# Column-table pieces built and loaded between the last row tables, next x sent one chunk at a time

## The edit

The pieces of the column tables are built between the last row tables: (1, 0) ahead of row step 6, (0, 1) ahead of row step 7, (1, 1) last. Each is saved, and its table loaded, as soon as it is there; only the first half of the layer-1 table, whose place holds the pieces, waits for all saves. The six early chunks of the next x are each sent after the one before has landed, for every tile. Three factor loads of the second set of rows move from between tile 0's stores to ahead of them.

```diff
--- before.py
+++ after.py
@@ -118,8 +118,9 @@
         "dve": [("first", 0), ("piece", (0, 0))] + [
             ("rows", (0, layer, r)) for r in by_vector for layer in range(LAYERS)],
         "pool": [("first", 1)] + [
-            ("rows", (0, layer, r)) for r in range(STEPS) if r not in by_vector for layer in range(LAYERS)] + [
-            ("piece", piece) for piece in pieces[1:]] + [
+            ("rows", (0, layer, r)) for r in (1, 2, 4, 5) for layer in range(LAYERS)] + [
+            ("piece", (1, 0))] + [("rows", (0, layer, 6)) for layer in range(LAYERS)] + [
+            ("piece", (0, 1))] + [("rows", (0, layer, 7)) for layer in range(LAYERS)] + [("piece", (1, 1))] + [
             ("rows", (s, layer, r)) for s in range(1, LANE_SETS) for r in range(STEPS) for layer in range(LAYERS)],
     }
 
@@ -338,7 +339,7 @@
         def load_columns(eng, tile, ph, part, lo, hi):
             layer, bl = LAYER[ph], TILES[tile][1]
             eng.wait_ge(saved[pieces.index((layer, bl))], 32)
-            if (tile, ph) == (0, "k1"):
+            if (tile, ph, part) == (0, "k1", 0):
                 for n in range(len(pieces)):
                     eng.wait_ge(saved[n], 32)
             some = columns[layer, bl].rearrange("h m f -> (h m) f")[:, lo * STEP * M:hi * STEP * M]
@@ -354,7 +355,10 @@
                 return of[first:first + CHUNK_PAIRS, :, 0, :, :, :].rearrange(
                     "a h (p s) t w -> s (h p) a (t w)", s=LANE_SETS)[lanes]
 
-            def load_x(tile, c):
+            def load_x(tile, c, behind=None):
+
+                if behind is not None:
+                    sp.wait_ge(x_loaded[tile % 2][behind], tile // 2 * 16 + 16)
                 if tile:
                     shift = (base_of(tile) - base_of(tile - 1)) // CHUNK_PAIRS
                     if 0 <= c + shift < CHUNKS:
@@ -423,30 +427,51 @@
 
             free = CHUNKS - SHARED_PAIRS // CHUNK_PAIRS
             own_items = len(items["pool"]) - STEPS * LAYERS
-            row_items = {0: (range(9, own_items), range(own_items, own_items + 3)),
-                         1: (range(own_items + 3, own_items + 11), range(own_items + 11, len(items["pool"])))}
+            paced_items = {1: range(own_items + 11, len(items["pool"]))}
             for tile in range(len(TILES)):
-                if tile and new_table(tile):
-                    wait_phase_spread(sp, tile - 1, "k1")
-                    load_table(tile, "k1")
                 coming = list(columns_order(tile + 1))
-                sent = 0
-                for i in row_items.get(tile, (range(0),))[0]:
-                    load_factors(sp, "pool", i)
-                    if i % 2 and sent < free:
-                        load_x(tile + 1, coming[sent])
-                        sent += 1
-                if tile < LAST:
-                    for n in range(sent, free):
-                        load_x(tile + 1, coming[n])
-                    if tile == 0:
-                        for n in range(1, len(pieces)):
-                            save(sp, n)
+                if tile == 0:
+                    load_factors(sp, "pool", 9)
+                    load_x(1, coming[0])
+                    load_factors(sp, "pool", 10)
+                    load_factors(sp, "pool", 11)
+                    load_x(1, coming[1], coming[0])
+                    load_factors(sp, "pool", 12)
+                    save(sp, 1)
+                    load_x(1, coming[2], coming[1])
+                    load_columns(sp, 0, "k1", 1, STEPS // 2, STEPS)
+                    load_factors(sp, "pool", 13)
+                    load_x(1, coming[3], coming[2])
+                    load_factors(sp, "pool", 14)
+                    load_factors(sp, "pool", 15)
+                    save(sp, 2)
+                    load_x(1, coming[4], coming[3])
+                    wait_phase_spread(sp, tile, "k0")
+                    load_table(1, "k0")
+                    load_factors(sp, "pool", 16)
+                    load_factors(sp, "pool", 17)
+                    load_x(1, coming[5], coming[4])
+                    save(sp, 3)
+                    load_columns(sp, 0, "k1", 0, 0, STEPS // 2)
+                    load_factors(sp, "pool", 18)
+                elif tile < LAST:
+                    if new_table(tile):
+                        wait_phase_spread(sp, tile - 1, "k1")
                         load_table(tile, "k1")
+                    for n in range(free):
+                        if tile == 1:
+                            load_factors(sp, "pool", own_items + 3 + n)
+                        load_x(tile + 1, coming[n], coming[n - 1] if n else None)
+                    if tile == 1:
+                        load_factors(sp, "pool", own_items + 9)
+                        load_factors(sp, "pool", own_items + 10)
                     if new_table(tile + 1):
                         wait_phase_spread(sp, tile, "k0")
                         load_table(tile + 1, "k0")
-                paced = list(row_items.get(tile, ((), range(0)))[1])
+                elif new_table(tile):
+                    wait_phase_spread(sp, tile - 1, "k1")
+                    load_table(tile, "k1")
+                paced = list(paced_items.get(tile, ()))
                 leaving = [block_of(tile, "k1", n) // CHUNK_GROUPS for n in range(0, GROUPS, CHUNK_GROUPS)]
                 for n, c in enumerate(leaving):
                     store(tile, c)
```

## What the kernel has to compute

```python
wI = w + eye(16)
ret = einsum('BGMTS,GMN->BGNTS', x, wI)
hq = einsum('BGMTS,BTGIM->BGITS', x, qw1)          # I = 2
ret = ret + einsum('BGITS,BTGIM->BGMTS', hq, qw2)  # rows
hk = einsum('BGMTS,BSGIM->BGITS', x, kw1)
ret = ret + einsum('BGITS,BSGIM->BGMTS', hk, kw2)  # columns
ret = ret + x * qdd(t) + x * kdd(s)
```

## Baseline

| | us |
|---|---|
| median of 3 runs | 431.11 |
| lowest and highest | 429.41, 449.18 |
| profiled execution, its own time | 429.51 |
| its span (slowest core) | 427.4 |
| spans of the 8 cores | 416.3 to 427.4 |

### Profiler output for the unedited kernel

The page is one execution under the profiler, slowest core; times in us unless marked ns, Lnnn a source line. Parts: engine busy times, 40 slices in busy tenths (PEclk is TensorE's granted clock), DMA queues, the critical chain, the costliest instruction groups (busy, mean ns, idle before and its releaser), DMA issues.

```text
span 427.4 us, 18302 instructions; the slowest of 8 cores (416.3 to 427.4 us)
## 1 busy us (share of the span) xinstructions
PE 328.2 (77%) x8248; PEld 315.0 (74%) x8248; DVE 262.1 (61%) x355; ACT 243.7 (57%) x510; POOL 126.1 (29%) x162
## 2 busy tenths in 40 slices
PE   8719799871958769579875758689986577999992
PEld 8609799760958659578775748689976576999992
DVE  3409959742555547678465446658675546795772
ACT  1123568753655536678784444748984644898430
POOL 1664888840020006588733361000000000000000
PEclk9967999986897889999998789979999989899998
DMA  7999955656299997745299997940199995001998
GB/s 163 277 276 286 279 139 114 144 183 198 56 252 294 309 316 174 251 133 156 80 269 296 294 324 212 249 150 5 46 273 302 312 309 150 5 5 23 265 261 245
DMA packets 82733, 86.28 MB, mean 202 GB/s; under 512 B 10464, under 2 KB 77024, under 8 KB 82656
## 3 DMA queue, kind: packets, MB, share of 16 engines
q1 hardware_dynamic: 81040, 83.78, 68.1%
q10 hardware_dynamic: 1616, 1.34, 1.3%
HBM read 50.50 MB, written 34.60 MB: 199 GB/s over the span
## 4 chain that ended last, share of the span: by engine, by line
PE 45%; DMA 23%; POOL 11%; issue 9%; SPq 8%; DVE 3%; POOLq 0%
PE prod L592 45%; DMA outer<-x_tiles 9%; DMA out_tiles<-outer 6%; DMA pool_factors<-q_factors 5%; POOL pool_factors L289 3%; SPq L317 2%; POOL pool_factors L291 2%; SPq L379 2%; SPq L367 2%; DMA k_table<-columns 2%; POOL pool_factors L293 2%; POOL q_table L305 2%; DVE outer L513 2%; POOL pool_factors L298 2%; DVE ring_own L483 1%
## 5 line engine op out<-in xcount | busy, mean ns | idle before, releaser
L592 PE MATMUL prod<-outer,ring_own 64*64 64x128 f32 x4096 | 272.6, 288 | 43.5 <-issue 27.5
L592 PE MATMUL prod<-inner,ring_swap 64*64 64x128 f32 x4096 | 269.4, 287 | 46.4 <-DMA outer<-x_tiles 21.6
L592 PEld LDWEIGHTS prod<-inner,ring_swap 64*64 64x64 f32 x4096 | 256.5, 187 | 55.7 <-issue 49.1
L592 PEld LDWEIGHTS prod<-outer,ring_own 64*64 64x64 f32 x4096 | 258.1, 187 | 47.3 <-issue 30.1
L513 DVE TENSOR_TENSOR outer<-prod,outer 128x512 f32<-128x512 f32 x128 | 86.6, 689 | 85.3 <-PE prod L592 78.8
L544 ACT ACTIVATE inner<-prod 128x512 f32<-128x512 f32 x128 | 74.0, 596 | 103.3 <-PE prod L592 95.9
L513 DVE TENSOR_TENSOR inner<-prod,inner 128x512 f32<-128x512 f32 x128 | 84.4, 686 | 37.4 <-PE prod L592 35.2
L544 ACT ACTIVATE outer<-prod 128x512 f32<-128x512 f32 x128 | 71.3, 592 | 51.1 <-PE prod L592 50.3
L529 ACT ACTIVATE ring_swap<-k_table,same_e 128x256 f32<-128x256 f32 x128 | 54.4, 498 | 14.6 <-PE prod L592 10.8
L289 POOL TENSOR_TENSOR pool_factors<-pool_factors 128x512 f32<-128x512 f32 x32 | 34.5, 1079 | 83.2 <-DMA pool_factors<-q_factors 72.5
L529 ACT ACTIVATE ring_swap<-q_table,same_e 128x256 f32<-128x256 f32 x124 | 52.7, 499 | 0.0
(11 more groups left out here) (21 smaller groups left out, 18.9 us busy)
## 6 DMA issues: line engine op xcount, KB each, us to landing
outer<-x_tiles SPq DMA_DIRECT2D x64, 512.0 KB, 8.5
out_tiles<-outer SPq DMA_DIRECT2D x128, 256.0 KB, 5.3
pool_factors<-q_factors SPq DMA_DIRECT2D x28, 280.0 KB, 8.3
k_table<-columns SPq DMA_DIRECT2D x10, 512.0 KB, 7.9
outer<-q_factors SPq DMA_DIRECT2D x4, 280.0 KB, 13.1
pool_factors<-k_factors SPq DMA_DIRECT2D x3, 280.0 KB, 4.6
columns<-k_table SPq DMA_DIRECT2D x6, 128.0 KB, 4.5
k_table<-columns ACTq DMA_DIRECT2D x1, 512.0 KB, 10.8
```

The source lines that it names most:

```text
L592: last = pe.matmul(prod[there * HALF:(there + 1) * HALF, bank(*group), j, :], ring[stream][rows, at % RINGS, :, :, one - first_matrix(tile ...
```

## Timing with the edit

The kernel now needs 3.0% less time.

| | before | after |
|---|---|---|
| median, us | 433.61 (5 runs; 429.41 to 449.18) | 420.72 (5 runs; 419.44 to 427.20) |
| profiled execution, its own time | 429.51 | 420.11 |
| its span (slowest core) | 427.4 | 418.0 |

The ratio after to before is 0.9704, with a 95% interval of 0.9639 to 0.9770: 12.7 us of 430, clearly faster. Some executions run longer, often with the cores of one die at a lower clock: the ratios leave them out, the medians count them, and the profiled executions of the kernel after (cores 4 to 7 some 4 us behind cores 0 to 3), factors_back, tables_early and rows_late are among them. The phase lengths are means of all eight cores, and only what repeats from kernel to kernel is built on.

The account below looks back on a forecast made before the run. The prediction held the kernel bound by its transfers, not matmuls, where the change acts. Gains of 9.4 + 1.3 + 5 less 3 gave 12.7 us off about 430.5: 418 us, range 409 to 426.

Parts of the forecast that it names:

- Removed: 9.4 us of wait, on the path since the stores follow it.: End of tile 0's row phase: VectorE's wait for a column table goes, saving 9.4 us ahead of tile 0's stores.
- the 91 foreseen: Tile 0's row phase: with piece (0, 1) built earlier, its save and table load end near 91 us, ahead of need.
- the row tables that are now built later: The last row tables come up to 11 us later, by estimate still before their spreads.
- about 2.5 us by their bytes, half counted: Stretch of tile 0's stores at 290 GB/s: three 280 KB factor loads leave it, counted as 1.3 us gained.
- I count 5 of these 9.4 us: Holes of 3.62 and 5.79 us after x chunks sent together: sending x in rows thins the bursts, 5 us gained.
- 3 us back: Tile 3's table load moves behind five landings, to about 290 us, landing about 297, wanted near 294: 3 us lost.
- The other side: Late x rows make each tile's column table hold VectorE 5 us or more: 434 us; slower by over 2% had 0.04.

Follow-up runs that it names:

- factors_back: The full change with its three 280 KB factor loads put back between tile 0's stores; 420.69 us, ratio to before 0.9751.
- tables_early: The kernel before, with tile 1's layer-0 column table and half of tile 0's layer-1 table loaded early, using another block's factors; ratio 0.9908.
- rows_late: The kernel before, with early x chunks sent one after the other only for tiles 2 and 3, not tile 1; 429.29 us, ratio 0.9865.

## Review

### Why the prediction was right, and which terms were off

The prediction was 418 us, in a range of 409 to 426, with 0.76 on faster by over 2%. The kernel took 420.72 us, ratio 0.9704 (0.9639 to 0.9770). The mechanisms were right: a column table came sooner and was no longer waited for, and loads of x sent singly shortened TensorE's holes. The sizes were not: the table wait was taken at twice its worth, the loss behind tile 3's table also at twice, and the bursts and factor loads somewhat low by the middles of the runs. The errors partly cancelled, and that 418 came so near to 420.72 is partly luck. A row phase below is the stretch in which a tile's q0 and q1 run.

- **Main cause.** It is two things of about one size, as far as the runs resolve it. One is VectorE's wait for a column table at the end of tile 0's row phase: with only that table's two loads put back late in the changed kernel, the ratio rose from 0.9704 (0.9639 to 0.9770) to 0.9814 (0.9751 to 0.9877), 4.7 us, as VectorE waited 4.4 us again in the mean. With two tables loaded early in the old kernel, from another block's factors, the wait was gone and the ratio was 0.9908, 4.0 us. The other is TensorE's gaps, in which no data is awaited, behind bursts of x loads: with x spaced for tiles 2 and 3 alone, the old kernel ran at 0.9865 (0.9794 to 0.9937), 5.8 us, and its row phases of tiles 1 and 2 were 4.8 us shorter together. That these gaps are waits for instruction blocks is read from when they end, and no run changed the blocks themselves. About 2 us more come with three factor loads moved ahead of the stretch at full DMA, by a run with them put back (0.9751), but its interval reaches across. 4.7 and 5.8 and 2.0 make 12.5, beside 12.7 measured; each has an uncertainty of some 3 to 5 us, so the fit of the sum proves little.
- **"Removed: 9.4 us of wait, on the path since the stores follow it."** The wait went to nothing: on core 4 the table landed at 89.7 us, near the 91 foreseen and 10 us before its use, and neither VectorE nor ScalarE waited for one of the row tables that are now built later. But the wait was worth 4.7 us, half of the term. First, 9.44 us was that of one core, the slowest; the eight cores waited 2.4 to 9.4 us, 6.1 in the mean. Second, the same row phase took other losses: tables, saves and factor loads now run in it (DMA share 0.66 instead of 0.53), and TensorE's gaps of over 0.15 us that end at the landing of an instruction block went from 6.2 to 8.7 us a core. The phase became 2.9 us shorter.
- **Three factor loads, "about 2.5 us by their bytes, half counted" (1.3 us).** Three loads of 280 KB at 290 GB/s are about 3 us, so that the term should have been 1.5. The phase that they left (tile 0's k1 with tile 1's k0) shortened by 1.6 us; with them put back it grew by 1.3 us while the phase ahead shrank by 1.9. Net 2.0 us by the ratios, unresolved by the intervals.
- **Bursts of x, "I count 5 of these 9.4 us".** Confirmed in kind and near in size. Tile 2's row phase was 41.3, 41.3 and 42.1 us in the three kernels that send its six chunks at once, and 37.9 to 39.5 in the five that send them singly. In tile 1's row phase the two kernels with two chunks sent together took 42.8 and 43.7 us, the six others 38.9 to 40.4. The loss is double: behind a gap of 4.38 us the granted clock was 0.50. In tile 2's row phase 1.7 of the 3.4 us are idle time and 1.8 are a shorter busy time at a clock of 0.990 instead of 0.930.
- **"3 us back" by tile 3's table load moved behind the chunks.** Issued at 278.51 us, not near 290 (a chunk landed about every 4 us), it held VectorE for 0.9 to 2.4 us, 1.5 in the mean: half of the term.
- **The other side**, rows of x so late that a table waits on them, exists. With x in rows and the old order of pieces, SyncE stood 11.19 us at three chunks ahead of the saves, the table wait grew from 6.1 to 11.6 us, and the kernel took 0.9999 (0.9949 to 1.0049) of its time: the whole gain of the spacing was gone. With tile 1's x left unspaced the wait was 5.9 us and the gain was there. In the change this is avoided as the saves and table loads stand between the chunks.

Whether the rows of x add time on top of the new order is shown in the phases (tile 2's row phase 41.3 us without, 37.9 with), and not by the whole times: 0.9778 (0.9709 to 0.9846) without against 0.9704 (0.9639 to 0.9770), with medians of 420.56 and 420.72 us. How the DMA engines delay an instruction block was not measured: the records hold when its transfer ran (median 1.0 us), not when it was asked for. The Trainium skill, "DMA: Bandwidth & Descriptors", section "Queues, rings and completion order", says that each engine takes turns between the queues that have work, a packet at a time; a block would then wait longer behind busy queues. The traces agree as far as the gaps shrink with the bursts (4.9 to 3.1 us in tile 2's row phase), and no run here shows the turn itself.

### What to carry to other kernels

When a queue issues transfers in program order, a wait put before one transfer is paid by everything behind it: pace loads only where nothing urgent stands behind them, and put the save and load of a late table between them. Size a wait by the mean of the cores and by what else the freed time will hold, not by the slowest core's idle row. When a matmul engine sits idle with no releaser, look at the instruction queue beside it and at what burst of transfers was sent some microseconds earlier; spreading that burst can be worth the gap and the slow clock behind it, as long as what is moved does not bring new gaps elsewhere.

### What the runs showed of the hardware

- Of 243 TensorE gaps of over 1 us in the kernel before, 98 end 1.2 to 1.6 us after a 16 KB transfer of the instruction queue has landed. Gaps that end 0.9 to 1.8 us after one sum to 38.9 us a core in the kernel before and 40.1 after, the largest over 5 us. The change moved them (tile 1's row phase from 7.5 to 4.3 us, tile 2's from 4.9 to 3.1) more than it removed them: tile 0's row phase has 8.7 us of them instead of 6.2, and the phase of tile 0's k1 with tile 1's k0 has 12.4 instead of 9.1. With x spaced and all else as before they sum to about 32 us.
- In the 4.6 us behind a gap of 4.38 us the granted clock was 0.50.
- A 512 KB load of x, sent only after the one before had landed in a quiet phase, came in about every 4 us (six issued over 20.97 us); sent six at once they landed 5.4 to 10.7 us after their issue, 8.6 in the median (core 4).
